# Two attention and expert layers on one core: slot arithmetic in half steps, earlier first products, stores on ScalarE

## The chip, the cores and the metric

One core of a Trainium2 chip runs the whole program. The metric is the device time of one execution in microseconds.

## The reference, cut to what matters

`x` holds 32 batches of 112 rows of 256 numbers, the context 32 batches of 375 rows. Layer L0 attends to the context with 8 heads of 128, then each row goes to 8 of 64 experts and through a shared block. Layer L1 attends again and has a feed-forward block of 8 experts, 2 to a row. The change lies in L0.

```python
x = x + tanh(g_xattn[0]) * L0_xattn(ctx, layernorm(x), ...)
def L0_ffn(z):
    shared = silu(z @ sh_gate_w) * (z @ sh_up_w) @ sh_down_w
    topk_idx, w = route(z, router_w, e_bias)      # 8 of 64, in 4 of 8 groups
    o = (silu(z @ gate_w[e]) * (z @ up_w[e])) @ down_w[e]   # of each chosen expert e
    return shared + sum over the chosen of w * o
x = x + tanh(g_ffn[0]) * L0_ffn(layernorm(x))
```

## The kernel before, in words

Each engine has a list of its own, written out by hand, and waits on semaphores. `attention_and_grouped_ffn` holds the first three stages. A product in full precision is made of three matmuls (`mm3`, lines 74 to 76) of high and low parts; ScalarE makes the high part by a copy, VectorE or GpSimd the low part by a subtraction.

**Setup** (lines 248 to 362). SP loads the K part of Wkv, Wq, the V part of Wkv and Wo, each 1 MB. ScalarE issues ten small loads and the router, waits for all eleven, takes tanh of two gates and then makes the high parts of twelve turned pairs of weights. TensorE waits for the same eleven (line 335), turns the biases (line 336), then the pairs (line 345). VectorE copies the turned biases (line 306) and makes the low parts (line 310). Behind the pairs come high and low parts of the biases, of bv (L296, L316) and of Wo (L298, L319), and with them TensorE folds the biases (`bvo_ps`, `bqk_ps`) and the weights.

**Attention** works two batches at a time in a pipeline (`attention_pipeline`); its last steps, for routing, run over into the next block.

**Shared stage** (line 1140 on). 7 blocks of 512 rows times 4 slices of the shared weights give 28 products p. For each, TensorE does `gate_up(p)` and `down(p - 1)`; ScalarE does the Silu (L1298) and the high part of h (L1302); VectorE does the product of gate and up (L1387), up to p = 13 the low part of h (L1258; GpSimd after that), and `add(p - 1)` (L1327) into X. Between these, VectorE does the routing of the last four batches: `choose`, `place` (from L866 on), and counts tiles at p = 5 to 7. Ahead of the loop stand: on SP the loads of the weights (`load_w`), of the turned rows `zT_raw` (`load_zT`, six of seven) and then a step that, among others, stores the turned rows of batches 28 and 29 (line 483), the slots and weights of the pair before, reads back a batch of normalised rows (line 494) and stores the last normalised rows, for which it waits (line 497); on ScalarE `high_rows` (L1285), `turned_rows` (L602, waits for that store) and `odds_of` (L608); on VectorE `choose`, `low_rows` (L1317) and `place`; on TensorE `rows_turn`, `logits` and `ranks` (lines 1085 to 1089). GpSimd scatters the normalised rows to the slots of their experts (L540). At the end SP waits for the places of the tiles, writes them out (L1235), fills the end of each expert's region with zeros (64 DMAs, L1240), reads the places back (L1243) and stores X in seven parts, each as its last `add` is done (L1246).

**Routed stage** (`routed_experts`). 176 tiles of 256 slots, each with its expert's weights (384 KB) and rows (256 KB) loaded and results (256 KB) stored by SP. Four of each buffer. For tile b an engine's step also works on tiles ahead and behind: TensorE turns the rows of b + 1, does `down` for b - 2 and gate and up for b; ScalarE does high parts (L2428, L2433, L2442) and the Silu (L2438); GpSimd the low part of the weights (L2414), then of h (L2418); VectorE the low part of the turned rows (L2472), the results' copy (L2477) and the product of gate and up (L2482). `steps` writes out the first 32 of these and loops over the rest by four, apart from the last few.

In the same stage VectorE rewrites the slot numbers of all 3584 rows, since the regions of the experts are packed. `move_slots(n)` is one step behind the product of tile n + 2: a copy (L2453), then for each of the 8 choices a comparison (L2460), a product (L2463) and a sum (L2465) over [112, 32 x 64] numbers, and a subtraction (L2458). 26 steps in 26 tiles, each behind the one before by a semaphore. The result is stored after the last tile.

After these come the strided attention, and softmax routing with dense experts.

## Time and profile before

| | us |
|---|---|
| median of three runs (2791.02 to 2799.6) | 2793.45 |
| the profiled execution | 2795.61 |
| its span | 2793.9 |
| setup, until the first latent rows | 0 to 60 |
| attention | 60 to 1279 |
| shared stage | 1291 to 1464 |
| routed stage | 1464 to 2018 |
| strided attention, softmax routing and dense experts | 2018 to 2794 |

A row of the timeline gives start and duration in us, the engine (PE is TensorE, PEld its weight load, DVE VectorE, ACT ScalarE, POOL GpSimd, SP the DMA issues of SyncE), line, operation and what it writes and reads; the bracket gives the idle time before it and what ended that. A DMA issue in the timeline lasts as long as the issue, not the transfer. The mean granted clock of TensorE is 0.939 of full speed.

### The profile page before, as it was taken

How to read it: one execution, taken by the hardware profiler on the slowest of the kernel's cores; microseconds unless marked ns; L12 is line 12 of the kernel's file. 1: busy time of each engine (PE TensorE's matmuls, PEld its weight loads, DVE VectorE, ACT ScalarE, POOL GpSimd, SP SyncE). 2: the span in 40 equal slices, each digit the busy share in tenths (PEclk: the TensorE clock that was granted, in tenths of full speed). 3: DMA queues.
4: the chain of work that ended last, by engine and by line, in shares of the span. 5: the costliest groups of instructions: out<-in, count | busy, mean ns of one | idle time of the engine just before them, and what ended most of it. 6: DMA issues, size and time to landing. Idle time of an engine off the chain costs nothing. (4 is left out here: it accounts for less than half of the span.)

```text
span 2793.9 us, 53477 instructions
## 1 busy us (share of the span) xinstructions
PE 2428.7 (87%) x15863; PEld 2194.9 (79%) x15863; DVE 1941.8 (70%) x5074; ACT 1161.5 (42%) x2503; POOL 1515.3 (54%) x1447
## 2 busy tenths in 40 slices
PE   4799999999999999995787899999778878669998
PEld 4699888888888888884676789988667666548887
DVE  3677888888888888884858855555456666555555
ACT  2344444444444444442224567677522222133332
POOL 0433455444555555544328988888777777323333
PEclk8899999999999999997999999999877787689999
DMA  2001111111111111115477799999744444300001
GB/s 83 24 22 30 45 45 49 55 54 54 57 57 49 52 52 57 53 46 169 132 238 239 258 314 321 320 315 319 252 132 123 128 132 128 104 23 12 12 10 53
DMA packets 251189, 322.77 MB, mean 116 GB/s; under 512 B 47308, under 2 KB 199208, under 8 KB 251080
## 3 DMA queue, kind: packets, MB, share of 16 engines
q1 hardware_dynamic: 216434, 254.48, 28.5%
q0 software_dynamic: 24576, 58.75, 6.9%
q10 hardware_dynamic: 10070, 8.17, 1.0%
q8 instruction: 57, 0.93, 0.1%
q14 instruction: 52, 0.43, 0.1%
HBM read 206.67 MB, written 114.64 MB: 115 GB/s over the span
## 5 line engine op out<-in xcount | busy, mean ns | idle before, releaser
L618 ACT ACTIVATE probs<-score_ps,nmax 128x487 f32<-128x487 f32 x224 | 149.7, 668 | 533.4 <-DVE nmax L732 533.4
L2414 POOL TENSOR_TENSOR r_w_lo<-r_w_raw,r_w_hi 128x768 fp32r<-128x768 f32 x176 | 325.4, 1849 | 69.4 <-ACT r_w_hi L2433 66.9
L540 POOL DMA_INDIRECT slots_in<-z_now,e_slot x256 | 251.0, 980 | 94.8 <-issue 83.6
L2060 POOL DMA_INDIRECT c_got<-slots_out,c_slot x256 | 252.1, 985 | 76.5 <-issue 68.6
L2472 DVE TENSOR_TENSOR r_xT_lo<-r_turn_ps,r_xT_hi 128x512 fp32r<-128x512 f32 x176 | 121.4, 690 | 160.8 <-ACT r_xT_hi L2428 160.8
L74 PE MATMUL fill_ps<-pT_hi,xn_hi 125*128 125x448 f32 (+1 forms) x512 | 191.6, 374 | 26.5 <-ACT e_odds L608 14.0
L74 PE MATMUL r_up_ps<-r_xT_hi,r_w_hi 128*128 128x256 f32 x704 | 200.8, 285 | 1.4 <-DVE r_xT_lo L2472 1.3
L75 PE MATMUL r_up_ps<-r_xT_lo,r_w_hi 128*128 128x256 f32 x704 | 199.7, 284 | 0.0
L76 PE MATMUL r_up_ps<-r_xT_hi,r_w_lo 128*128 128x256 f32 x704 | 199.6, 284 | 0.0
L1700 POOL TENSOR_TENSOR L_h_lo<-L_h,L_h_hi 128x512 fp32r<-128x512 f32 x70 | 90.7, 1296 | 192.1 <-ACT L_h_hi L1734 192.1
L74 PE MATMUL score_ps<-xT_hi,qk_hi 128*128 128x488 f32 x448 | 191.1, 427 | 0.0
L76 PE MATMUL fill_ps<-pT_hi,xn_lo 125*128 125x448 f32 (+1 forms) x512 | 186.9, 365 | 0.0
L75 PE MATMUL fill_ps<-pT_lo,xn_hi 125*128 125x448 f32 (+1 forms) x512 | 186.8, 365 | 0.0
L2433 ACT ACTIVATE r_w_hi<-r_w_raw 128x768 fp32r<-128x768 f32 x176 | 148.0, 841 | 62.8 <-DMA r_w_raw<-in_L_ffn_packed 61.6
L76 PE MATMUL score_ps<-xT_hi,qk_lo 128*128 128x488 f32 x448 | 173.7, 388 | 0.0
L75 PE MATMUL score_ps<-xT_lo,qk_hi 128*128 128x488 f32 x448 | 173.3, 387 | 0.0
L748 DVE TENSOR_TENSOR pT_lo<-turn_ps,pT_hi 125x512 fp32r<-125x512 f32 x224 | 152.9, 683 | 23.9 <-ACT pT_hi L611 23.3
L2418 POOL TENSOR_TENSOR r_h_lo<-r_h,r_h_hi 128x256 fp32r<-128x256 f32 x176 | 160.3, 911 | 8.3 <-ACT r_h_hi L2442 8.3
L74 PE MATMUL r_down_ps<-r_w_hi,r_h_hi 128*128 128x256 f32 x352 | 115.5, 328 | 54.8 <-POOL r_h_lo L2418 53.9
L743 DVE TENSOR_SCALAR probs<-probs,rinv 128x487 f32<-128x487 f32 x224 | 156.7, 700 | 8.1 <-DVE rinv L738 0.2
L979 PE MATMUL turn_ps<-ident_a,probs 128*125 128x128 f32 x896 | 138.2, 277 | 23.8 <-DVE probs L743 23.8
L1751 DVE SCALAR_TENSOR_TENSOR X<-L_down_ps,L_weight,X 128x256 f32<-128x256 f32 x280 | 116.2, 478 | 51.7 <-PE L_down_ps L76 51.7
(369 smaller groups left out, 8299.6 us busy)
## 6 DMA issues: line engine op xcount, KB each, us to landing
r_w_raw<-in_L_ffn_packed SPq DMA_DIRECT2D x176, 384.0 KB, 4.8
r_rows<-slots_in SPq DMA_DIRECT2D x176, 256.0 KB, 4.4
slots_out<-r_y SPq DMA_DIRECT2D x176, 256.0 KB, 4.8
slots_in<-s_zeros SPq DMA_DIRECT2D x64, 256.0 KB, 2.1
ctx_raw<-in_ctx SPq DMA_DIRECT2D x32, 375.0 KB
c_cT<-in_ctx_T SPq DMA_DIRECT2D x32, 368.0 KB, 3.4
slots_in<-z_now,e_slot POOLq DMA_INDIRECT x256, 2.5
c_got<-slots_out,c_slot POOLq DMA_INDIRECT x256, 2.7
```

The costliest lines, as they stand in the source:

```text
L74: nc.tensor.matmul(out, lh, rh, start=start, stop=False)
L75: nc.tensor.matmul(out, lh, rl, start=False, stop=False)
L76: return nc.tensor.matmul(out, ll, rh, start=False, stop=stop)
L540: nc.gpsimd.indirect_dma_start(out=xs, out_offset=bass.IndirectOffsetOnAxis(ap=slot[:, p, k:k + 1], axis=0), in_=z_now[p][:, :], in_offset ...
L618: nc.scalar.activation(probs[n][:, :], score_ps[:, n, 0:KEYS], ACT.Exp, bias=nmax[:, n:n + 1], accum_out=rowsum[:, n:n + 1]).then_inc(exp_ ...
L743: nc.vector.tensor_scalar(probs[n][:, :], probs[n][:, :], rinv[:, n:n + 1], None, MUL).then_inc(probs_done, 1)
L748: nc.vector.tensor_tensor(dst[1], src, dst[0].bitcast(F32), SUB).then_inc(done, 1)
L979: last = nc.tensor.transpose(turn_ps[0:MP, n, k * 128:(k + 1) * 128], probs[n][:, kc_col[k]:kc_col[k] + MP], ident[:, :])
L2060: nc.gpsimd.indirect_dma_start(out=got[p][k][:, :], out_offset=None, in_=ys, in_offset=bass.IndirectOffsetOnAxis(ap=slot_now[p][:, k:k + 1 ...
L2414: nc.gpsimd.tensor_tensor(lo[:, :], buf(w_raw, d)[:, :], hi[:, :].bitcast(F32), SUB).then_inc(w_done, 1)
L2418: nc.gpsimd.tensor_tensor(lo[:, :], buf(h32, b)[:, :], hi[:, :].bitcast(F32), SUB).then_inc(h_done, 1)
L2433: nc.scalar.activation(buf(w, d)[0][:, :], buf(w_raw, d)[:, :], ACT.Copy).then_inc(w_hi_done, 1)
```

## The change

Setup: TensorE turns the weight pairs first and waits for the small loads behind them; the tanh and the copy of the turned biases move behind the pairs too. Shared stage: the first `gate_up` comes ahead of the routing's products, `high_rows(1)` and `low_rows(1)` move up, SP does the step with the stores behind the first row load; the writing and reading back of the places and the stores of X go to ScalarE's queue. Routed stage: each comparison, product and sum is done in two halves of 16 batches, a step behind every second tile, so 50 steps over 100 tiles, and the first 104 steps of every engine are written out.

```diff
@@ setup
             @block.scalar
...
                 act.dma_start(router[:, :, :], routerT).then_inc(small_in, 16)
-                act.wait_ge(small_in, 16 * (len(small) + 1))
-                nc.scalar.activation(gate_f[:, :], gate_f[:, :], ACT.Tanh)
-                nc.scalar.activation(gate[:, :], gate[:, :], ACT.Tanh).then_inc(gate_ok, 1)
                 for g in range(N_PAIRS):
...
+                act.wait_ge(small_in, 16 * (len(small) + 1))
+                nc.scalar.activation(gate_f[:, :], gate_f[:, :], ACT.Tanh)
+                nc.scalar.activation(gate[:, :], gate[:, :], ACT.Tanh).then_inc(gate_ok, 1)
                 act.wait_ge(bias_ok, 1)
             @block.vector
-                dve.wait_ge(turned, 1)
-                nc.vector.tensor_copy(biasT[:, :], biasT_ps[:, 0:2 * H]).then_inc(bias_ok, 1)
                 for g in range(N_PAIRS):
...
+                dve.wait_ge(bias_mm, 1)
+                nc.vector.tensor_copy(biasT[:, :], biasT_ps[:, 0:2 * H]).then_inc(bias_ok, 1)
                 dve.wait_ge(bias_ok, 1)
             @block.tensor
                 pe.wait_ge(ident_ok, 2)
-                pe.wait_ge(small_in, 16 * 11)
-                nc.tensor.transpose(biasT_ps[:, 0:2 * H], bias_rows[:, :], ident[0:2 * H, 0:2 * H])
                 for g in range(N_PAIRS):
...
                     last.then_inc(turned, 1)
+                pe.wait_ge(small_in, 16 * 11)
+                nc.tensor.transpose(biasT_ps[:, 0:2 * H], bias_rows[:, :], ident[0:2 * H, 0:2 * H]).then_inc(bias_mm, 1)
                 pe.wait_ge(lo_ok, N_WO)
@@ shared stage, SP
                 load_w(0)
-                for b in range(NBLK - 1):
+                load_zT(0)
+                step((NB + 1) % 2, near(NB + 1, NB))
+                for b in range(1, NBLK - 1):
                     load_zT(b)
                 load_w(1)
-                step((NB + 1) % 2, near(NB + 1, NB))
...
-                sp.wait_ge(places_ok, 1)
-                with nc.allow_non_contiguous_dma(reason="one number from each partition"):
-                    sp.dma_start(places.rearrange("j p -> p j"), place_i[:, :]).then_inc(places_out, 16)
                 sp.wait_ge(ends_ok, 1)
...
-                sp.wait_ge(places_out, 16)
-                sp.dma_start(tile_place[0:1, :], places.rearrange("(o j) p -> o (j p)", o=1)).then_inc(places_in, 16)
-                for j in range(NBLK):
-                    sp.wait_ge(added, (NE - 1) * NBLK + j + 1)
-                    sp.dma_start(out_v[:, B * j:B * (j + 1), :], X[:, B * j:B * (j + 1), :]).then_inc(x_stored, 16)
-                sp.wait_ge(places_in, 16)
                 sp.wait_ge(filled, 16 * NR)
                 sp.wait_ge(slots_stored, 16 * NB)
-                sp.wait_ge(x_stored, 16 * NBLK)
@@ shared stage, ScalarE
+                def store(j):
+                    act.wait_ge(added, (NE - 1) * NBLK + j + 1)
+                    act.dma_start(out_v[:, B * j:B * (j + 1), :], X[:, B * j:B * (j + 1), :]).then_inc(x_stored, 16)
...
                 high_rows(0)
+                high_rows(1)
                 turned_rows(pairs[1])
                 odds_of(pairs[1])
-                high_rows(1)
                 for p in range(POS):
...
+                    if p == 10:
+                        act.wait_ge(places_ok, 1)
+                        with nc.allow_non_contiguous_dma(reason="one number from each partition"):
+                            act.dma_start(places.rearrange("j p -> p j"), place_i[:, :]).then_inc(places_out, 16)
+                    if p == 13:
+                        act.wait_ge(places_out, 16)
+                        act.dma_start(tile_place[0:1, :], places.rearrange("(o j) p -> o (j p)", o=1)).then_inc(places_in, 16)
+                    if p >= POS - NBLK + 2:
+                        store(p - (POS - NBLK + 2))
+                for j in range(NBLK - 2, NBLK):
+                    store(j)
+                act.wait_ge(places_in, 16)
+                act.wait_ge(x_stored, 16 * NBLK)
@@ shared stage, VectorE
+                low_rows(1)
                 for r in (1, 2):
                     place(pairs[0], r, first)
-                low_rows(1)
                 for p in range(POS):
@@ shared stage, TensorE
+                gate_up(0)
                 rows_turn(pairs[1], None, None)
                 logits(pairs[1], None)
                 ranks(pairs[0], None)
...
-                    gate_up(p)
+                    if p:
+                        gate_up(p)
@@ routed_experts
-        MOVES = 3 * TOP + 2
+        HALVES, APART = 2, 2
+        MOVES = 3 * TOP * HALVES + 2
+        KNOWN = 2 + APART * MOVES + 2
...
-            for off in range(-2, 30):
+            for off in range(-2, KNOWN - 2):
                 at(0, off)
-            with eng.Fori(0, (NT - 32) // 4) as i:
-                for off in range(30, 34):
+            with eng.Fori(0, (NT - KNOWN) // 4) as i:
+                for off in range(KNOWN - 2, KNOWN + 2):
                     at(i, off)
...
-                k, part = divmod(n - 1, 3)
+                k, part = divmod(n - 1, 3 * HALVES)
+                part, half = divmod(part, HALVES)
+                rows_now = slice(half * NB // HALVES, (half + 1) * NB // HALVES)
+                each_row = [Q, NB // HALVES, NR]
...
-                    last = V.tensor_tensor(hit[:, :, :], hit[:, :, :], less[:, :].unsqueeze(1).broadcast_to(EACH_ROW), MUL)
+                    last = V.tensor_tensor(hit[:, rows_now, :], hit[:, rows_now, :], less[:, :].unsqueeze(1).broadcast_to(each_row), MUL)
...
-                    if b.first(2 + MOVES) and not b.first(2):
-                        move_slots(b.off - 2)
+                    if b.first(2 + APART * MOVES) and not b.first(2) and b.off % APART == 0:
+                        move_slots((b.off - 2) // APART)
```

## Rows read from the trace of the kernel before

**Rows 1.** Windows view, two calls: us, each engine's busy (x instructions), PEclk, DMA share, GB/s
```profile
1312.60:1384.00 71.40, 54.15 (x267) 44.82 (x267) 59.85 (x203) 20.96 (x32) 33.88 (x32) 0.89 0.44 127
1384.00:1458.60 74.60, 71.48 (x415) 62.99 (x413) 45.44 (x97) 21.72 (x36) 19.92 (x15) 1.00 0.73 242
...
1481.00:1583.30 102.30, 74.71 (x581) 69.05 (x580) 101.54 (x105) 50.30 (x105) 95.45 (x53) 1.00 0.70 234
1583.30:2009.70 426.40, 398.77 (x3238) 383.49 (x3237) 245.87 (x445) 297.04 (x588) 372.04 (x294) 1.00 0.95 313
```

**Rows 2.** Timeline, setup: start us, us, engine, line, out<-in, [idle before <-releaser]
```profile
2.30 0.96 SPq L257 DMA_DIRECT2D wo_raw<-in_L_xattn_Wo  x1
...
10.14 1.28 ACT L288 ACT_TABLE_LOAD   x1 [10.14 <-issue]
...
29.28 0.94 ACT L296 ACTIVATE bv_hi<-biasT 128x896 fp32r<-128x896 f32 x1
30.12 1.90 ACT L298 ACTIVATE wo_hi<-wo_raw 128x2048 fp32r<-128x2048 f32 x1
...
20.32 0.26 PE L336 MATMUL biasT_ps<-ident_a,bias_rows 16*128 16x16 f32 x1 [20.32 <-DMA router_a<-in_L_ffn_routerT]
...
34.39 0.55 PE L74 MATMUL bvo_ps<-wo_hi,bv_hi 128*112 128x256 f32 x1 [5.75 <-DVE wo_lo L319]
...
32.05 2.29 DVE L319 TENSOR_TENSOR wo_lo<-wo_raw,wo_hi 128x2048 fp32r<-128x2048 f32 x1 [0.64 <-ACT wo_hi L298]
```

**Rows 3.** DMA view, 0 to 60 us: issues, KB each, median us from issue to landing
```profile
wkv_raw<-in_L_xattn_Wkv SPq DMA_DIRECT2D x2, 1024.0 KB, 13.4
...
wo_raw<-in_L_xattn_Wo SPq DMA_DIRECT2D x1, 1024.0 KB, 17.7
```

**Rows 4.** Timeline, start of the shared stage, by engine
```profile
1298.54 0.59 SPq L483 DMA_DIRECT2D zT_rows<-zT  x1
...
1310.05 0.54 ACT L602 ACTIVATE zT<-fill_ps 128x448 f32<-128x448 f32 x1 [11.68 <-DMA zT_rows<-zT]
...
1312.64 0.77 PE L74 MATMUL s_gate_ps<-s_zT_hi,s_w_hi 128*128 128x512 f32 x1
...
1298.41 1.23 DVE L1317 TENSOR_TENSOR s_zT_lo<-s_zT_raw,s_zT_hi 128x1024 fp32r<-128x1024 f32 x1 [0.65 <-ACT s_zT_hi L1285]
...
1312.87 0.29 DVE L866 TENSOR_TENSOR e_rank<-fill_ps,e_next_slot 112x128 f32<-112x128 f32 x1 [8.63 <-PE fill_ps L1089]
...
1316.60 0.69 DVE L1387 TENSOR_TENSOR s_h<-s_gated,s_up_ps 128x512 f32<-128x512 f32 x1 [1.02 <-PE s_up_ps L76]
```

**Rows 5.** Timeline of SP's DMA issues, end of the shared stage
```profile
1376.25 73.87 SPq L1240 DMA_DIRECT2D slots_in<-s_zeros  x64
...
1450.58 8.42 SPq L1246 DMA_DIRECT2D x<-s_X  x7
```

**Rows 6.** Groups by form: engine, line, shapes, count; busy us, mean ns; idle before, releaser
```profile
L2463 DVE TENSOR_TENSOR r_hit<-r_hit,less 112x2048 f32<-112x2048 f32 x8 | 24.7, 3091 | 0.0
...
L2465 DVE TENSOR_REDUCE r_moved<-r_hit 112x32 f32<-112x2048 f32 x8 | 18.2, 2274 | 0.0
...
L2418 POOL TENSOR_TENSOR r_h_lo<-r_h,r_h_hi 128x256 fp32r<-128x256 f32 x25 | 47.7, 1908 | 4.5 <-ACT r_h_hi L2442 4.5
...
L2418 POOL TENSOR_TENSOR r_h_lo<-r_h,r_h_hi 128x256 fp32r<-128x256 f32 x147 | 109.6, 746 | 0.7 <-ACT r_h_hi L2442 0.7
```

**Rows 7.** Timeline, routed stage: one moved tile, then one later tile
```profile
1509.75 2.27 DVE L2460 TENSOR_TENSOR r_hit<-r_slot_f,regions 112x2048 f32<-112x2048 f32 x1
...
1510.35 2.27 POOL L2418 TENSOR_TENSOR r_h_lo<-r_h,r_h_hi 128x256 fp32r<-128x256 f32 x1 [0.66 <-ACT r_h_hi L2442]
...
1587.90 0.69 DVE L2472 TENSOR_TENSOR r_xT_lo<-r_turn_ps,r_xT_hi 128x512 fp32r<-128x512 f32 x1 [0.97 <-ACT r_xT_hi L2428]
```

**Rows 8.** DMA view, 1482 to 1583 us: instruction queues, packets, MB, share
```profile
q8 instruction: 5, 0.08, 0.3%
q14 instruction: 4, 0.03, 0.1%
```

More of the change, by code:

```diff
@@ L231, in attention_and_grouped_ffn @@
             N_CONSTS = 2 * len(xT) + 1
-            every_ok = sem("every_ok")
+            every_ok, bias_mm = sem("every_ok"), sem("bias_mm")
             def turned_pair(g):
@@ L1197, in _ @@
                 step = sync_parts(sp)
-                x_v, out_v = ((a if len(a.shape) == 2 else a.rearrange("b q d -> (b q) d")).rearrange("(t p) d -> p t d", p=128)
-                              for a in (x1, x_out))
+                x_v = (x1 if len(x1.shape) == 2 else x1.rearrange("b q d -> (b q) d")).rearrange("(t p) d -> p t d", p=128)
                 def load_zT(b):
@@ L1275, in _ @@
                 _, normed, turned_rows, odds_of = scalar_parts(act)
+                out_v = (x_out if len(x_out.shape) == 2 else x_out.rearrange("b q d -> (b q) d")).rearrange("(t p) d -> p t d", p=128)
+                def store(j):
+                    act.wait_ge(added, (NE - 1) * NBLK + j + 1)
+                    act.dma_start(out_v[:, B * j:B * (j + 1), :], X[:, B * j:B * (j + 1), :]).then_inc(x_stored, 16)
                 def high_weights(e):
@@ L2367, in steps @@
                 at(0, off)
-        assert NT % 4 == 0
+        assert NT % 4 == 0 and KNOWN % 4 == 0 and NT > KNOWN
         @block.sync
@@ L2459, in move_slots @@
                 elif n and part == 0:
-                    last = V.tensor_tensor(hit[:, :, :], slot_f[:, :, k:k + 1].broadcast_to(EACH_ROW),
-                                           regions[:, :].unsqueeze(1).broadcast_to(EACH_ROW), ALU.is_ge)
+                    last = V.tensor_tensor(hit[:, rows_now, :], slot_f[:, rows_now, k:k + 1].broadcast_to(each_row),
+                                           regions[:, :].unsqueeze(1).broadcast_to(each_row), ALU.is_ge)
                 elif n and part == 1:
-                    last = V.tensor_tensor(hit[:, :, :], hit[:, :, :], less[:, :].unsqueeze(1).broadcast_to(EACH_ROW), MUL)
+                    last = V.tensor_tensor(hit[:, rows_now, :], hit[:, rows_now, :], less[:, :].unsqueeze(1).broadcast_to(each_row), MUL)
                 elif n:
-                    last = V.tensor_reduce(moved[:, :, k:k + 1].rearrange("q b a -> q (b a)"), hit[:, :, :], AX.X, ADD)
+                    last = V.tensor_reduce(moved[:, rows_now, k:k + 1].rearrange("q b a -> q (b a)"), hit[:, rows_now, :], AX.X, ADD)
                 last.then_inc(moving, 1)
```

## Prediction

> **What bounds the kernel now.** I first read the table of the span in 40 slices and cut it into stages. The edits lie in three of them: the setup (0 to 60 us), the shared stage (1291 to 1464 us) and the routed stage (1464 to 2018 us). The other stages run the same code before and after, so I give them no change.
>
> In the setup the view of waits and the timeline show TensorE doing nothing for 20.3 us. Its first instruction is the turn of the biases, and that waits for eleven small loads, the last of which is the router's [rows 2]. The reader should see two things there: everything that follows is one chain, and the large weights come in earlier or at the same time [rows 3].
>
> In the shared stage the timeline shows a hole ahead of the loop. SP issues the store of the turned rows at 1298.54, behind seven loads; ScalarE waits 11.68 us for it, VectorE 8.63 us for the ranks that hang on it [rows 4]. From 1312.6 to 1384 the loop goes at VectorE's pace (59.85 of 71.4 us busy, with short waits for ScalarE between), from 1384 on at TensorE's (71.48 of 74.6) [rows 1]. So what VectorE starts earlier, the stage ends earlier.
>
> In the routed stage two rates stand side by side. While the slots are moved, VectorE is busy 101.54 of 102.30 us and DMA at 0.70; afterwards DMA is at 0.95 and VectorE at 58% [rows 1]. VectorE bounds the first part, DMA the second. GpSimd's count gives the pace: 25 tiles in the 99 us of the first window, 3.96 us each; 147 in 422 us of the second, 2.87 us each [rows 6]. Twenty-six tiles at 1.09 us too much are 28 us.
>
> **Part 1, setup order.** The chain ahead of the first product of the folded biases runs: small loads, bias turn, copy, 0.94 us high part of bv, 1.90 us high part of Wo, 2.29 us low part, product at 34.39 [rows 2]. Today the twelve turned pairs and their copies stand between the first two links. After the change the pairs go first: the K, Q and V weights are issued ahead of Wo on the same queue, and 13.4 us from issue is the value shown for the former [rows 3], so V is in by about 16 us and its four pairs are done by about 19. Wo lands at 2.30 + 17.7 = 20.0 us, the small loads at 20.3 as before (their issues don't move). Then 20.3 + 0.26 turn + 0.6 for copy and small high part (estimate from 29.28 less what precedes it) + 0.94 + 1.90 + 2.29 = 26.3 us. Gain 34.4 - 26.3 = 8.1; I take 8.0. The two tanh go behind the copies, beside the bias turn and its copy, and cost nothing as long as they are shorter than these. The table load of 1.28 us now lies under the wait [rows 2]; if it landed behind the copies the gain is 6.7, and if V came as late as Wo it is about 5. Range 5 to 8.5.
>
> **Part 2, start of the shared stage.** The store of the turned rows, and the stores and the load that share its step, go past five row loads and one weight load; the five loads now stand behind SP's wait for the last normalised row, and behind three stores and a load of about 0.6 us of issue each, as the one in [rows 4]: some 2.4 us later. The first product hides that. That product can start when the low rows are done, 1298.41 + 1.23 = 1299.6, instead of 1312.64. It takes 3.9 us (1312.64 to 1316.6 less the wait's tail) [rows 4], 0.7 more as TensorE starts cold: until 1304.3. Then turn, copy, logits and ranks: 2.8 us from the copy to the ranks' reader [rows 4], and about 0.5 for the turn, as the store has long landed: 1307.5. The high and low parts of the second block of rows lie in this time on ScalarE and VectorE. ScalarE then needs the Silu table (1.28, the same price as [rows 2]) and the Silu (a copy as wide takes 0.54 [rows 4]), so VectorE's first product of gate and up starts at 1309.2 instead of 1316.60. Gain 7.4; I take 7.5. Between 4 (the second rows late by one landing) and 10 (the ranks not on the path). The rest of VectorE's list is unchanged, so the shift is carried to 1384 and then by TensorE to the end.
>
> **Part 3, stores and places on ScalarE.** SP is busy with 64 fills until 1450.1 and issues the seven X stores in 8.42 us only then; the last is issued 0.1 to 0.4 us after the last add [rows 5], so SP is not late but the seven pile up in front of the end. Spread over the last products, only the last is left: gain 1 us, between 0 and 2. ScalarE is busy 21.72 of 74.6 us there [rows 1], and each store's add is one step old, so its waits cost nothing. What stands behind them is the next Silu, with ScalarE idle for two thirds of each product. Without this part the fills, 73.87 us long, would have held the shift back; now they need not wait for the places either and start earlier by more than the shift.
>
> **Part 4, the slots.** 26 steps become 50 on every second tile, 48 of them half as long: 2.27 us becomes about 1.2, 3.09 about 1.6 [rows 6, 7] (half plus a fixed part of 0.1). The total grows slightly, about 65 us against 62, spread over 100 tiles. Two tiles at the later rate are 5.74 us. VectorE is 58% busy, so 2.4 us are free a pair, for 1.2 to 1.6. But place matters more than sum. The step stands between the product of gate and up and the next low rows, where VectorE idles 0.97 us [rows 7]; it overhangs by 0.2 or 0.6. And it holds GpSimd: a low part that takes 746 ns alone takes 1908 on average in the moved tiles, with one begun 0.6 us after a comparison, ending 0.6 us after it [rows 6, 7]. A half step ends 1.2 or 1.6 us after it begins, when GpSimd is mostly still in the low weights, so I expect 0 to 0.4 us. GpSimd's own work is 372.04 / 147 = 2.53 us a tile [rows 1, 6], 0.34 below the pace; DMA sets the pace and takes this up. Forecast: 28 us less 3 for jitter, so 25. If nothing of the overhang is taken up, 32 x 0.2 + 16 x 0.6 = 16 us are lost and the gain is 12. No more than 28.
>
> The straight code grows by 72 tiles on each engine. Nine instruction packets for 26 tiles [rows 8] make 25 more, about 0.3 MB; at 313 GB/s [rows 1] that is 1 us of DMA. Whether such a packet is late while DMA is full no row shows: zero at one end, 0.5 us each or 12 us at the other (the nearest short stall is of that size). I take 1.
>
> By the Trainium skill (Runtime: NRT & Kernel Launch, section "Instruction fetch mechanics") a taken branch outside the fetched window makes the engine wait for its code, so a loop costs more than straight code; no row here shows such a wait, and what it would make is the second rival.
>
> **Sum.** 8 + 7.5 + 1 + 25 - 1 = 40.5 us. The profiled execution took 2795.61 us (span 2793.9); that gives 2755.1. It stands 2.2 above the median of the three runs, 2793.45; against that, 2753.
>
> **The rivals.**
> 1. *The half steps cost their overhang.* For it: VectorE's step stands right in the chain of the hidden product, and the 0.34 us are a mean. Against: DMA is at 0.95. Gain of part 4 is 12 instead of 25: 2766. Chance 0.17.
> 2. *The later pace is not DMA's but the loop's.* 2.87 less 2.53 is 0.34 a tile, 1.4 us a turn of four tiles; 18 turns fewer would give 24 us more: 2729. Against: the DMA share of 0.95 [rows 1]. Chance 0.04. [...]
> 3. *The shared stage gives nothing back early.* The shift meets something that does not move: the scatters on GpSimd or X arriving late. Against: no wait of [rows 4] names GpSimd or X. Then 6 of the 7.5 us are missing: 2759. Chance 0.10.
> 4. *Slower: VectorE takes nothing in.* If each half step lengthens a tile by its whole length, in the tiles after the 26th as before it, part 4 costs 65 against today's 28: 37 us lost, less 16.5 of the other parts: 2793 + 20 = 2814. It decides from 0.9 us a step on (28 + 16.5 over 50). Against: today's whole steps of 2.4 us mean cost only 1.09. Chance 0.03.
> 5. *An edit does nothing.* If the small loads wait on something else in the setup, part 1 is missing: 2761. Chance 0.04.
>
> **How the numbers follow.** Forecast 0.62, its own range 2747 to 2759. The predicted time is 2753. The range reaches up to rival 1 and the low end of each part: 2743 to 2770. A measurement tells this kernel from no change at about 0.3%, 8 us. All cases but the fourth, and a few mixtures, gain more: faster 0.94, within 0.3% 0.02, slower 0.04.
>
> **What would show it.** TensorE's first turn at about 12 us or less and the bias product near 26; a first shared product near 1299.6 less 8, and its stage about 7.5 us shorter; the steps of the slots as 48 halves between 1.2 and 1.6 us, spread to tile 100; a pace near 2.87 from the first tiles on with DMA above 0.9; low parts on GpSimd at 0.7 to 1.2 us. Wrong, if the pace of the tiles up to 100 stays above 3.0, if it differs from that of the later ones by more than 0.1, or if the routed stage shrinks by less than 15 us.

## The result and the profile after

The kernel after takes 2775.22 us (median of 5 runs, 2773.35 to 2778.78) against 2794.16 for the kernel before (5 runs, 2791.02 to 2799.6): a ratio of 0.9933, 95% interval 0.9922 to 0.9944. That is 18.9 us faster where 40.5 were forecast, and 2775.2 lies above the range of 2743 to 2770. The profiled execution took 2775.22 us (span 2773.5), 20.4 less than that of before.

Where the 20.4 us lie can be read from one instruction, VectorE's copy of a tile's result in the routed stage: the first of the 176 starts at 1465.78 instead of 1481.06, the last at 1990.81 instead of 2009.66. So 15.3 us came before the routed stage (setup, shared stage and stores; 16.5 forecast), 3.6 in it (24 forecast, part 4 less its code), 1.5 behind it, where no edit lies. These are two single traces. The head of the shared stage lies 5 to 6 us apart between traces with the same code ahead of it (1282.29 to 1287.64 in those with the new setup; 1291.31, 1291.84 and 1297.58 in those with the old one), so the 15.3 is rough.

The 3.6 is itself a difference of two large numbers. From result 0 to result 24 (counted from 0) the kernel before takes 96.0 us and the one after 75.1, 20.9 less; from 24 to 96 they take 206.6 and 223.6, 17.0 more; the rest is equal within 0.4. What the first tiles gained, the next 72 gave back.

**Setup.** The timeline of after, to hold against [rows 2]:

```profile
10.11 1.28 ACT L290 ACT_TABLE_LOAD   x1 [10.11 <-issue]
...
21.71 0.93 ACT L296 ACTIVATE bv_hi<-biasT 128x896 fp32r<-128x896 f32 x1
22.55 1.89 ACT L298 ACTIVATE wo_hi<-wo_raw 128x2048 fp32r<-128x2048 f32 x1
...
24.48 2.29 DVE L319 TENSOR_TENSOR wo_lo<-wo_raw,wo_hi 128x2048 fp32r<-128x2048 f32 x1 [0.71 <-ACT wo_hi L298]
...
21.07 0.28 PE L347 MATMUL biasT_ps<-ident_a,bias_rows 16*128 16x16 f32 x1 [3.26 <-DMA router_a<-in_L_ffn_routerT]
...
26.83 0.56 PE L74 MATMUL bvo_ps<-wo_hi,bv_hi 128*112 128x256 f32 x1 [5.47 <-DVE wo_lo L319]
```

The reader should see the same chain as before, with the same durations, and without the turned pairs in it: from bias turn to product it now takes 5.8 us. The product comes at 26.83, against 26.3 forecast and 34.39 before. TensorE still waits 3.26 us for the router, but now the pairs are already done. In all fourteen traces with the new setup the product comes between 25.76 and 26.87. The table load stays hidden.

**Start of the shared stage**, to hold against [rows 4] and [rows 5]:

```profile
1286.15 0.57 SPq L483 DMA_DIRECT2D zT_rows<-zT  x1
...
1348.28 74.98 SPq L1237 DMA_DIRECT2D slots_in<-s_zeros  x64
...
1300.36 0.29 DVE L866 TENSOR_TENSOR e_rank<-fill_ps,e_next_slot 112x128 f32<-112x128 f32 x1 [1.56 <-PE fill_ps L1089]
...
1302.79 0.69 DVE L1395 TENSOR_TENSOR s_h<-s_gated,s_up_ps 128x512 f32<-128x512 f32 x1
...
1298.49 0.54 ACT L602 ACTIVATE zT<-fill_ps 128x448 f32<-128x448 f32 x1 [2.61 <-PE fill_ps L1100]
...
1439.30 5.83 ACTq L1270 DMA_DIRECT2D x<-s_X  x3
...
1293.21 0.77 PE L74 MATMUL s_gate_ps<-s_zT_hi,s_w_hi 128*128 128x512 f32 x1 [20.77 <-DVE s_zT_lo L1325]
```

VectorE's wait for the ranks is 1.56 us instead of 8.63, ScalarE's for the turned rows 2.61 instead of 11.68. VectorE's first product of gate and up starts at 1302.79 instead of 1316.60: 13.8 us, of which 6.8 were there when the stage began (VectorE's statistics at its head start at 1285.04 against 1291.84), so 7.0 are the part's own. This distance, from the statistics to the first product of gate and up, is 17.2 to 18.3 us in the fourteen traces with the new start and 24.1 to 24.8 in the three with the old one. The last stores of X are issued by 1445.1, and the fills are out of SP's way by 1423.

**Routed stage**, the windows view (columns as in [rows 1]); first the three thirds of the straight code, then the loop:

```profile
1466.00:1573.00 107.00, 93.57 (x758) 89.47 (x757) 86.57 (x121) 67.40 (x137) 98.61 (x70) 1.00 0.90 288
1573.00:1680.00 107.00, 94.16 (x763) 90.11 (x762) 86.05 (x121) 68.20 (x139) 98.03 (x69) 1.00 0.93 298
1680.00:1787.00 107.00, 94.35 (x760) 89.84 (x759) 82.37 (x121) 67.98 (x138) 96.36 (x71) 1.00 0.93 296
1850.00:1957.00 107.00, 100.75 (x817) 96.54 (x816) 62.10 (x113) 73.95 (x149) 93.99 (x75) 1.00 0.97 317
```

VectorE no longer fills the stretch in which the slots are moved (about 80% busy, not 99%), as intended. But the busiest engine there is now GpSimd: 98.6 of 107 us in the first third, though it handles fewer instructions than in the loop. DMA moves 288 to 298 GB/s, not 317. The groups by form, 1466 to 1790 us (columns as in [rows 6]), say why:

```profile
L2475 DVE TENSOR_TENSOR r_hit<-r_slot_f,regions 112x1024 f32<-112x1024 f32 x16 | 36.2, 2263 | 0.0
L2478 DVE TENSOR_TENSOR r_hit<-r_hit,less 112x1024 f32<-112x1024 f32 x16 | 35.8, 2236 | 0.0
L2480 DVE TENSOR_REDUCE r_moved<-r_hit 112x16 f32<-112x1024 f32 x16 | 19.4, 1215 | 0.0
...
L2426 POOL TENSOR_TENSOR r_w_lo<-r_w_raw,r_w_hi 128x768 fp32r<-128x768 f32 x104 | 192.3, 1849 | 28.0 <-ACT r_w_hi L2445 27.4
L2430 POOL TENSOR_TENSOR r_h_lo<-r_h,r_h_hi 128x256 fp32r<-128x256 f32 x105 | 109.3, 1041 | 0.0
```

A half sum takes 1.2 us as forecast. A half comparison and a half product, over as many elements, take 2.25: halving them took off little (the whole ones of before: 2.39 and 3.09 us on average from 1481 to 1583.3). One tile's timeline shows where the other microsecond is:

```profile
1547.64 1.85 POOL L2426 TENSOR_TENSOR r_w_lo<-r_w_raw,r_w_hi 128x768 fp32r<-128x768 f32 x1 [0.41 <-ACT r_w_hi L2445]
...
1548.21 2.36 DVE L2475 TENSOR_TENSOR r_hit<-r_slot_f,regions 112x1024 f32<-112x1024 f32 x1
...
1549.44 1.73 POOL L2430 TENSOR_TENSOR r_h_lo<-r_h,r_h_hi 128x256 fp32r<-128x256 f32 x1
...
1542.31 1.21 DVE L2480 TENSOR_REDUCE r_moved<-r_hit 112x16 f32<-112x1024 f32 x1
...
1543.55 0.75 POOL L2430 TENSOR_TENSOR r_h_lo<-r_h,r_h_hi 128x256 fp32r<-128x256 f32 x1
```

The comparison starts at 1548.21 in the middle of GpSimd's low weights (until 1549.49) and ends 1.08 us after them, at 1550.57. GpSimd's next instruction starts meanwhile and ends 0.60 us after the comparison, at 1551.17: 1.73 us for what takes 0.74 alone. The two engines work one after the other: 1.85 + 1.08 + 0.73 = 3.66 us. The tile results fit: each of the 32 tiles with a comparison or product in it takes 3.62 us or more (median 3.64), while the median tile without a step takes 2.58. With a half sum (the last two rows) nothing of the kind happens: such a tile has a median of 2.66.

The same 3.6 us can be read on VectorE, though. In another such tile it works without a gap, and from one result's copy to the next, 1590.26 to 1593.88, it takes 3.62:

```profile
1590.26 0.68 DVE L2492 COPY r_y<-r_down_ps 128x512 f32<-128x512 f32 x1
1590.85 0.41 DVE L2497 TENSOR_TENSOR r_h<-r_gated,r_up_ps 128x256 f32<-128x256 f32 x1
1591.18 2.17 DVE L2475 TENSOR_TENSOR r_hit<-r_slot_f,regions 112x1024 f32<-112x1024 f32 x1
1593.28 0.68 DVE L2487 TENSOR_TENSOR r_xT_lo<-r_turn_ps,r_xT_hi 128x512 fp32r<-128x512 f32 x1
1593.88 0.68 DVE L2492 COPY r_y<-r_down_ps 128x512 f32<-128x512 f32 x1
```

The comparison's wait makes VectorE's round longer as well as GpSimd's, and which of the two holds the tile the trace does not say.

For the comparisons below, the **pace** is the mean distance between VectorE's copies of the results of tiles 24 to 96. For after these two rows give it: (1764.54 - 1540.92) / 72 = 3.106 us a tile. In the kernel before it is 2.870, with all but the last two of its 26 steps done by then.

```profile
1540.92 0.68 DVE L2492 COPY r_y<-r_down_ps 128x512 f32<-128x512 f32 x1
...
1764.54 0.68 DVE L2492 COPY r_y<-r_down_ps 128x512 f32<-128x512 f32 x1
```

### The profile page after: what moved, and what is told of

It is laid out like the page before. It is cut to its first block and busy times, and to the rows that moved or that the text cites. A ratio compares the mean times of both kernels' runs of the same rounds, so it can differ in the third digit from the quotient of the medians.

```text
span 2773.5 us, 52890 instructions
## 1 busy us (share of the span) xinstructions
PE 2426.6 (87%) x15863; PEld 2194.5 (79%) x15863; DVE 1965.4 (71%) x5098; ACT 1156.5 (42%) x2503; POOL 1513.6 (55%) x1447
## 5 line engine op out<-in xcount | busy, mean ns | idle before, releaser
L748 DVE TENSOR_TENSOR pT_lo<-turn_ps,pT_hi 125x512 fp32r<-125x512 f32 x224 | 152.9, 683 | 24.0 <-ACT pT_hi L611 23.4
L979 PE MATMUL turn_ps<-ident_a,probs 128*125 128x128 f32 x896 | 138.3, 277 | 24.1 <-DVE probs L743 24.1
```

Source lines behind the costliest of these rows:

```text
L748: nc.vector.tensor_tensor(dst[1], src, dst[0].bitcast(F32), SUB).then_inc(done, 1)
L979: last = nc.tensor.transpose(turn_ps[0:MP, n, k * 128:(k + 1) * 128], probs[n][:, kc_col[k]:kc_col[k] + MP], ident[:, :])
```

## The experiments

Three theories for the routed stage. **A**: a step with two operands in SBUF and GpSimd's subtractions, which read SBUF, exclude each other. **B**: any step is in the way of VectorE's next low part. **C**: the 104 tiles of straight code are slow in themselves. The time of a run is compared as a ratio to runs of the kernel before on the same chip, whose medians were 2794.0 to 2796.0.

| label | what it is | us | ratio (95%) | first to last result | pace |
|---|---|---|---|---|---|
| s1_slots_alone | before + part 4 | 2791.37 | 0.9987 (0.9978 to 0.9996) | 523.6 | 3.123 |
| s2_no_slots | before + parts 1 to 3 | 2782.39 | 0.9949 (0.9931 to 0.9967) | 531.3 | 2.902 |
| s3_reduces | after, sums for all steps | 2765.32, one run | | 516.5 | 3.019 |
| s4_tables_psum | after, tables in PSUM | 2767.43 | 0.9895 (0.9878 to 0.9912) | 515.9 | 2.997 |
| s5_no_moves | after, no steps | 2761.84 | 0.9878 (0.9861 to 0.9895) | 509.1 | 3.007 |
| s6_long_straight | s2, 104 straight tiles | 2787.89 | 0.9977 (0.9964 to 0.9989) | 541.8 | 3.031 |
| s7_vector_straight | after, straight on VectorE alone | 2778.41 | 0.9936 (0.9919 to 0.9952) | 526.1 | 3.151 |
| s8_psum_vector_straight | s4 and s7 together | 2756.45 | 0.9864 (0.9847 to 0.9880) | 511.1 | 2.950 |
| s9_setup_alone | before + part 1 | 2785.93 | 0.9967 (0.9955 to 0.9979) | 529.5 | 2.912 |
| s10_shared_alone | before + parts 2, 3 | 2789.31 | 0.9980 (0.9971 to 0.9989) | 530.0 | 2.904 |
| s11_quarters_psum | s8, quarters behind each tile | 2761.17 | 0.9869 (0.9853 to 0.9885) | 508.3 | 2.934 |
| s12_quarters_sbuf | s7, quarters behind each tile | 2768.35 | 0.9905 (0.9890 to 0.9920) | 517.6 | 3.019 |
| s13_tensor_straight | s8, TensorE straight too | 2763.23 | 0.9880 (0.9862 to 0.9899) | 511.0 | 2.980 |
| s14_others_straight | s8, ScalarE, GpSimd straight too | 2757.88 | 0.9866 (0.9849 to 0.9884) | 507.0 | 2.926 |
| s15_after_again | after | 2779.79 | 0.9933 (0.9917 to 0.9950) | 526.8 | 3.143 |

### The parts by themselves

s1 is the kernel before with the changed routed stage, s2 the kernel after with that of before; s9 and s10 take the setup and the shared stage alone.

> The kernel before with part 4 alone (half steps of the slots behind every second tile, 104 tiles of straight code). Setup and shared stage stay as before. If the parts add up, the routed stage is shorter by what the trace after shows, 3.6 us from the first to the last tile result: 2794.2 - 3.6 = 2790.6. If part 4 lost its gain only in company with the other parts (stores or fills that reach into it), it shows here: 2769 or less, with the 25 us that were forecast.

> The kernel after with the routed stage of before (whole steps behind each tile, 32 tiles of straight code); setup, shared stage and stores stay changed. If the parts add up: first tile result at 1465.8 as after, 15.3 us ahead of before, and 2794.2 - 15.3 = 2778.9. My forecast for the three parts was 16.5. If the earlier fills or stores had cost the routed stage something, its first 26 tiles would go slower than the 3.96 us of before.

> The kernel before with the setup order alone (part 1). The trace after shows the product of the folded biases 7.6 us earlier, but VectorE's statistics at the head of the shared stage only 6.8 earlier; the forecast said 8.0. If the attention stages pass it on: 2794 - 7 = 2787. If part of it is lost to a wait for data later on: 2790 or more.

> The kernel before with the shared stage alone (parts 2 and 3: first products and row store up, stores and places on ScalarE). The trace after shows the stage 8.7 us shorter from the normalisation to the first load of the routed stage: 2794 - 8.5 = 2785.5. If the shift is given back by the next stage: 2790.

Part 4 alone is worth 3.6 us (0.13%, interval 0.04 to 0.22), so its gain was not lost to the company of the others. Parts 1 to 3 together are worth 14.3 (0.0051 of 2796). In s2 the first result comes at 1468.58, 2.8 us later than in after; as the first results of kernels with these three parts lie anywhere from 1462.1 to 1468.6, this says nothing. Between first and last result s1 takes 5.0 us less than before, and s2 2.7 more. The setup alone gives 0.33% = 9.2 us (5.9 to 12.6), the shared stage 0.20% = 5.6 (3.1 to 8.1), less than the 8.5 expected, which lies just outside the interval. Its one trace, of its fastest execution (2784.03), has the first result 9.9 us early. Whether a later stage gives part of this back, as the second branch of the expectation has it, is open. The parts add up: 0.33 + 0.20 + 0.13 = 0.66%, against 0.67 measured for after.

### Steps with one operand from SBUF

s3 replaces the comparison and the product by the half sum. It leaves out the moving of the slots (they are only scaled into range), so the last gather reads other rows.

```
-    last = V.tensor_tensor(hit[:, rows_now, :], slot_f[...], regions[...], ALU.is_ge)
+    last = V.tensor_reduce(moved[...], hit[:, rows_now, :], AX.X, ADD)
-    last = V.tensor_tensor(hit[:, rows_now, :], hit[...], less[...], MUL)
+    last = V.tensor_reduce(moved[...], hit[:, rows_now, :], AX.X, ADD)
```

> The kernel after, each half comparison and half product of the slots replaced by the half sum (one operand from SBUF, 1.2 us); the slots are not moved, but scaled into range, so the last gather reads other rows. Theory A (a step with two operands in SBUF first waits for GpSimd's low weights, then holds its low rows, so each of the 32 such steps lengthens GpSimd's round by 1.05 us): all steps take 1.21 us, GpSimd's h_lo 0.74, the pace of the first 104 tiles falls from 3.10 to 2.9, first to last tile result from 525.0 to 505 us. Theory B (the step is in the way of VectorE's next low part, whatever it is): steps of 1.21 us as well, yet the pace falls little, to 3.05 at most 15% of the way. Theory C (the straight code of 104 tiles, or its fetch under a full DMA, is slow): pace stays at 3.1, 525 us.

s4 keeps the whole computation and only moves the two tables of 64 numbers to PSUM:

```
+    tables_ps = st.enter_context(nc.psum_tensor("r_tables_ps", [128, 512], F32))
+    regions_ps, less_ps = tables_ps[0:Q, 0:NR], tables_ps[0:Q, NR:2 * NR]
...
+    V.tensor_copy(regions_ps, regions[:, :])
+    V.tensor_copy(less_ps, less[:, :])
...
-    regions[:, :].unsqueeze(1).broadcast_to(each_row), ALU.is_ge)
+    regions_ps.unsqueeze(1).broadcast_to(each_row), ALU.is_ge)
```

(and the same for `less` in the product).

> The kernel after with the two small tables of the moves (the regions' starts and what each is to lose) copied once to PSUM, so each half comparison and half product has one operand in SBUF and one in PSUM; the arithmetic is the same. Theory A: these steps take 1.1 to 1.2 us instead of 2.26 and 2.24, GpSimd's h_lo 0.74 instead of 1.04 on average, the pace of the first 104 tiles is 2.9, and the time is 2775.2 - 20 = 2755. Theory B: the step still stands between the product and the next low part: 2770 to 2775. Theory C: 2775. If operands in PSUM don't change which port is taken: 2775, with steps of 2.2 us.

The groups of s4 by form, 1466 to 1770 us, with GpSimd's two below:

```profile
L2484 DVE TENSOR_REDUCE r_moved<-r_hit 112x16 f32<-112x1024 f32 x16 | 19.4, 1214 | 0.0
L2479 DVE TENSOR_TENSOR r_hit<-r_slot_f,r_tables_ps 112x1024 f32<-112x1024 f32 x16 | 19.4, 1214 | 0.0
L2482 DVE TENSOR_TENSOR r_hit<-r_hit,r_tables_ps 112x1024 f32<-112x1024 f32 x16 | 19.4, 1213 | 0.0
...
L2428 POOL TENSOR_TENSOR r_w_lo<-r_w_raw,r_w_hi 128x768 fp32r<-128x768 f32 x101 | 186.9, 1850 | 46.0 <-ACT r_w_hi L2447 45.0
L2432 POOL TENSOR_TENSOR r_h_lo<-r_h,r_h_hi 128x256 fp32r<-128x256 f32 x102 | 76.2, 747 | 0.8 <-ACT r_h_hi L2456 0.8
```

And one tile of it, as above for after:

```profile
1549.45 1.84 POOL L2428 TENSOR_TENSOR r_w_lo<-r_w_raw,r_w_hi 128x768 fp32r<-128x768 f32 x1 [1.16 <-ACT r_w_hi L2447]
...
1550.02 1.22 DVE L2479 TENSOR_TENSOR r_hit<-r_slot_f,r_tables_ps 112x1024 f32<-112x1024 f32 x1
...
1551.25 0.73 POOL L2432 TENSOR_TENSOR r_h_lo<-r_h,r_h_hi 128x256 fp32r<-128x256 f32 x1
```

The same comparison, begun as before 0.57 us into GpSimd's low weights, now takes 1.22 us and holds nothing: h_lo takes 0.73. That is theory A in every duration. The time fell from 0.9933 to 0.9895, 10.6 us (about 5 to 16 with both intervals; 9.1 between first and last result); expected were 20. Theory A's mechanism holds and half of its price: the pace stops at 3.00, not at 2.9, and s3 stops at the same place (3.019; 516.5 us from first to last result, where 505 was expected). Something else holds it there. And s4 takes the wait off both engines at once, so it does not say whether GpSimd's round or VectorE's held the tiles of after.

By the Trainium skill (SBUF — State Buffer, section "Who interferes with whom") a VectorE instruction with two inputs in SBUF and a GpSimd instruction that reads SBUF lock each other out for a whole instruction; a VectorE instruction with at most one such input, outside the two-port modes, does not, and a reduction never does on this chip. The traces agree in all three: 2.26 us for the comparison, 1.21 with a table in PSUM, 1.21 for the sum.

### What is left: steps or straight code

s5 leaves the 48 half steps out (work left out: the slots aren't moved). s6 lengthens the straight code of s2 and nothing else:

```
-            for off in range(-2, 30):
+            for off in range(-2, 102):
...
-            with eng.Fori(0, (NT - 32) // 4) as i:
-                for off in range(30, 34):
+            with eng.Fori(0, (NT - 104) // 4) as i:
+                for off in range(102, 106):
```

> The kernel after with the 48 half steps left out (only the first copy and one scaling of the slots at the end remain, so the last gather reads other rows); the 104 tiles of straight code stay. It asks what holds the pace at 3.0 when no step takes a port. If straight code is what slows the rest (30 instruction packets in 300 us, DMA at 306 GB/s against 317): pace 3.0 up to tile 104, first to last tile result 514 us or more. If the steps of 1.21 us still do it through VectorE: pace 2.88, 505 us.

> The kernel with the routed stage of before (whole steps behind the first 26 tiles), its straight code lengthened from 32 to 104 tiles on the four compute engines, and nothing else. Straight code costs: tiles 32 to 104 go at 3.0 instead of 2.89, and the time is 8 to 9 us above the same kernel with 32 tiles (2782). Straight code is free: no difference. If loops were the dearer form, as the Trainium skill says of taken branches, it would be some us faster.

Without any step the pace in straight code is 3.007, the same as with all steps in s4. So theory B is out as what holds the pace at 3.0: 48 steps of 1.21 us on VectorE cost nothing that the pace shows. They may not be free, though: from first to last result s5 takes 509.1 us, between the two expectations (514 or more, and 505) and 6.8 less than s4, of which 4.0 lie in the first 24 tiles; by the ratios it is 4.7 us less, with intervals that overlap.

Straight code alone makes 3.031 out of 2.902, and 2787.89 us out of 2782.39 (ratios 0.9977 and 0.9949, 7.8 us, roughly 2 to 14 with both intervals). The traces are clearer than the times: the four kernels with whole steps and 32 straight tiles (before, s2, s9, s10) have paces of 2.870 to 2.912 and take 528.6 to 531.3 us from first to last result, s6 takes 541.8. So theory C holds beside A. The DMA view of both, 1590 to 1740 us, s2 first:

```profile
DMA packets 35737, 47.66 MB, mean 318 GB/s; under 512 B 2493, under 2 KB 29090, under 8 KB 35737
...
q1 hardware_dynamic: 35737, 47.66, 97.3%
```

```profile
DMA packets 34165, 45.78 MB, mean 305 GB/s; under 512 B 2379, under 2 KB 27787, under 8 KB 34149
...
q1 hardware_dynamic: 34149, 45.57, 94.3%
q8 instruction: 9, 0.15, 0.4%
q14 instruction: 7, 0.06, 0.1%
```

Sixteen instruction packets take 0.5% of the DMA engines' time and yet the data queue's share falls by 3 points. In s2, which is in its loop here, there is no such packet in this stretch. The lower rate is not by itself the reason for the slower pace: the same bytes per tile at 3.031 instead of 2.902 us give it too (0.957 of the rate; 305 / 318 is 0.959). Where the time goes, the view of waits says: in these 150 us ScalarE waits 23.4 us for the weights' loads in s6 against 16.2 in s2, about 0.14 us a tile. That would be the whole difference, but the same wait lies anywhere from 15.6 to 19.3 in the seven kernels whose TensorE is in its loop here and whose pace no exclusion holds (before, s2, s8, s9, s10, s11, s14), and from 18.8 to 23.4 in the five in straight code (s3, s4, s5, s6, s13). It leans towards later loads; why they would be late is open.

### Both causes taken away

`steps` takes the number of straight tiles per engine; only VectorE, which alone has steps that differ from tile to tile, keeps 104:

```
-        def steps(eng, step):
+        def steps(eng, step, KNOWN=32):
...
-            steps(dve, step)
+            steps(dve, step, KNOWN)
```

> The kernel after, with 104 tiles of straight code on VectorE alone; TensorE, ScalarE and GpSimd loop after 32 tiles. The steps are the same, with two operands in SBUF. If the straight code costs through its fetch, most of it is TensorE's (40 instructions a tile against VectorE's 3 or 4): 3 to 8 us faster than after, 2769. If GpSimd's port is all that holds the pace there: 2775.

> Both: tables in PSUM, and straight code on VectorE alone. If the port and the code are the two causes, the pace is 2.89 from the first tiles on, first to last tile result 506 us, and the time 2767.4 - 10 = 2757. If the code is free: 2767.

s7 does not repeat s6's gain: 0.9936 is after's own ratio. The 3 to 8 us expected did not come. It seems that as long as the tiles with a comparison or product take 3.6 us, shorter code frees nothing. With the exclusion gone as well, s8 takes 2756.45 us, 0.9864: 8.7 us below s4 (2 to 15 with both intervals), 19.3 below after (14 to 25) by the ratios. It beats both kernels. Between first and last result the two steps are smaller: 525.0 or 526.8 in after, 515.9 in s4, 511.1 in s8, so 14 to 16 us of the 19.3 are seen in the routed stage itself. The pace of 2.950 is not the 2.89 expected either; what keeps it above the 2.870 to 2.912 of the kernels in their loops, 3 to 6 us over the 72 tiles, no run shows. Of the 9 instruction packets on q8 none is left:

```profile
DMA packets 35055, 46.77 MB, mean 312 GB/s; under 512 B 2445, under 2 KB 28534, under 8 KB 35052
...
q1 hardware_dynamic: 35052, 46.75, 97.2%
q14 instruction: 3, 0.02, 0.0%
```

### Quarter steps

Both with straight code on VectorE alone, with `HALVES, APART = 4, 1` and 104 known tiles; the tables in PSUM or in SBUF.

> Tables in PSUM, straight code on VectorE alone, and quarter steps behind every tile in place of half steps behind every second. A quarter step of 0.65 us fits into the 0.97 us for which VectorE idles ahead of each low part, a half step of 1.21 stands out by 0.24. If that overhang is what keeps the first 104 tiles at 2.95 against 2.90: 4 us faster than with halves, 2752. If it is taken up by the wait for DMA: 2756.

> The same with the tables in SBUF (straight code on VectorE alone, quarter steps behind every tile). Theory A (port): each quarter comparison and product waits for the end of GpSimd's low weights and then holds GpSimd for its own 0.55 us, so two tiles of three take 2.58 + 0.55 = 3.13 at least; pace 3.05 to 3.15 over the first 104 tiles, about 2770. Theory B (VectorE's overhang): the quarters fit in the idle time, pace 2.90, 2752 as with the tables in PSUM.

s11 (0.9869) can't be told from s8 (0.9864): the 0.24 us by which a half step stands out of the idle time cost nothing that the time shows. s12 is 10 us slower than s11 (4 to 16), with the same number and size of steps; only the place of the tables differs. So it is the exclusion that costs, not the steps as such. It does not separate the two engines, as the quarters, with their wait in them, no longer fit into VectorE's idle 0.97 us. Its pace of 3.019 lies below A's 3.05 to 3.15. Its groups by form, 1470 to 1750 us:

```profile
L2475 DVE TENSOR_TENSOR r_hit<-r_slot_f,regions 112x512 f32<-112x512 f32 x32 | 51.9, 1622 | 0.0
L2478 DVE TENSOR_TENSOR r_hit<-r_hit,less 112x512 f32<-112x512 f32 x32 | 50.5, 1578 | 0.0
...
L2480 DVE TENSOR_REDUCE r_moved<-r_hit 112x8 f32<-112x512 f32 x29 | 19.7, 679 | 0.0
```

A quarter with two operands in SBUF takes 1.6 us against 0.68: nearly 1 us of it is the wait for GpSimd, whatever the step's size. The smaller the step, the larger the share that is waiting.

### Which engine's straight code

> Tables in PSUM, 104 tiles of straight code on VectorE and TensorE; ScalarE and GpSimd loop after 32. If the straight code costs through TensorE's 40 instructions a tile: back to what all four engines cost, pace 3.00 in tiles 24 to 96, ratio to the kernel before 0.9895. If not: 2.95 and 0.9864, as with VectorE alone.

> Tables in PSUM, 104 tiles of straight code on VectorE, ScalarE and GpSimd; TensorE loops after 32. If TensorE's code is the cost: pace 2.95, ratio 0.9864. If any engine's straight code costs the same: some 3.00 and 0.989.

> The kernel after, unchanged, on the same chip as the two others: ratio 0.9933 as measured. Its pace in tiles 24 to 96, 3.106 in the one trace, says how far the paces of two executions of one kernel lie apart; I expect 0.03 or less.

The kernel after repeats its ratio of 0.9933; its pace is 3.143 this time, so two executions of one kernel lie 0.037 apart. Against that, TensorE's straight code (2.980, 0.9880) leans towards the price and ScalarE's and GpSimd's (2.926, 0.9866) to none, and TensorE's brings the nine packets on q8 back. The traces of the other runs fall the same way: the five kernels with 104 straight tiles on TensorE in which the exclusion plays no part there (s3, s4, s5, s6, s13) have paces of 2.980 to 3.031 and nine packets on q8 from 1590 to 1740, the seven with 32 (before, s2, s8, s9, s10, s11, s14) have 2.870 to 2.950 and none. But the intervals of the times overlap, s13 is not as slow as s4 (0.9895), and 2.950 and 2.980 are closer than two executions of one kernel. That TensorE's code is the larger part is likely, not shown. Nor is it shown by what the instruction packets, 0.5% of DMA time, would make the loads late, or whether it is the packets at all.

## Why the prediction was wrong

**Part 1, setup: right.** 8.0 forecast, 7.6 at the product, 9.2 (interval 5.9 to 12.6) by s9. The 0.5 us that the product is late against the forecast is the router's landing, 21.05 instead of 20.3. At the head of the shared stage 6.8 are left in the one trace; the 0.8 in between is less than the 5 us by which that head moves between traces with the same code ahead of it.

**Part 2 and part 3: right in the trace, perhaps too large in the time.** 7.5 and 1 forecast. The first product of gate and up is 7.0 us earlier by the part's own doing; from there to the first routed load the shift grows from 13.8 to 15.5 us, so the stage with its stores gives 8.7, against 8.5. By s10 they are worth 5.6 together (3.1 to 8.1), less than the sum of the two. Part 3 was not run alone. The 0.7 us for a cold TensorE is borne out roughly: the first product takes 4.9 us (1293.21 to 1298.1) instead of 3.9, with the granted clock at 0.50, the lower of its two levels, in its first 3.2 us, after 20.8 us of waiting.

**Part 4: the failed step.** It read: "A half step ends 1.2 or 1.6 us after it begins, when GpSimd is mostly still in the low weights, so I expect 0 to 0.4 us." The first half of the sentence was true of the sums only, and the conclusion was the wrong way round. That GpSimd is in the low weights then doesn't spare it; it makes the step wait for them, and then the step holds GpSimd for its own 1.08 us. The step and the two subtractions of a tile then take 1.85 + 1.08 + 0.73 = 3.66 us in a row, where 2.87 was forecast for a tile, and VectorE's own round in that tile is as long. Over the 105 tiles h_lo takes 109.3 us, 31 more than at 746 ns each, so about 1 us for each of the 32 comparisons and products, on an engine whose own work of 2.53 us a tile left 0.34 x 104 = 35 us to the pace of DMA. "DMA sets the pace and takes this up" was the second error: on paper it fits, but all 32 tiles with such a step took 3.62 us or more, and the pace came out at 3.106, not 2.87. That the pieces of 1 us and the waits for DMA do not cover each other because both come unevenly is an argument; no run tests it.

The rows had said so. In [rows 6] the product of whole size took 3091 ns and the sum of the same size 2274, with no reason in the arithmetic; the missing 0.82 us is the wait for GpSimd. Three more rows of before show it:

```profile
1507.86 1.84 POOL L2414 TENSOR_TENSOR r_w_lo<-r_w_raw,r_w_hi 128x768 fp32r<-128x768 f32 x1 [0.17 <-ACT r_w_hi L2433]
...
1512.58 1.84 POOL L2414 TENSOR_TENSOR r_w_lo<-r_w_raw,r_w_hi 128x768 fp32r<-128x768 f32 x1
...
1513.48 3.09 DVE L2463 TENSOR_TENSOR r_hit<-r_hit,less 112x2048 f32<-112x2048 f32 x1
```

The product begins 0.94 us before GpSimd's low weights end and takes 3.09; the comparison of [rows 7] begins at 1509.75, just after the low weights before it have ended (1509.70), and takes 2.27. I read the 1908 ns of h_lo as VectorE holding GpSimd, and never asked what GpSimd does to VectorE. Half of 3.09 was taken as 1.6; it was (3.09 - 0.82) / 2 + 1.05 = 2.2.

**The straight code: mis-sized.** Forecast 1 us, between 0 and 12. s6 measures 7.8 us beside whole steps (roughly 2 to 14). In after as it stands the code is hidden behind the exclusion (s7 against after: nothing), and it comes out as soon as that is gone: 8.7 us between s4 and s8. So the two causes together are worth 19.3 us (14 to 25), but taken away one at a time 10.6 and 0. Part 4 with its code fell short by 20.4 us (24 - 3.6); the two causes cover that within the intervals, by the ratios, and 14 to 16 of it by first and last result. The 3 us "for jitter" in the sum came from no row.

**The rivals.** None was this. Rival 1 gave the overhang of steps of 1.2 and 1.6 us as the cost. At that size it is not seen: s11 is no faster than s8, and s5 has the pace of s4. The overhang that after really had, 1.3 us with the wait in it, goes together with GpSimd's hold in every run, so its own share is open. Rival 2 (the loop is the dearer form) is refuted by s6 with the sign turned: the loop was the cheaper one. By the Trainium skill (Runtime: NRT & Kernel Launch, section "Instruction fetch mechanics") a taken branch stalls where its target lies outside the fetched window, and straight code streams mostly hidden. Here the condition of the first did not occur, as the loop of four tiles showed no instruction packet in 150 us (s2); and the second did not hold, as straight code cost 0.13 us a tile (s6). Rivals 3 and 5 did not occur. Rival 4 had the nearest form, a step that lengthens its tile by nearly its own length; over 50 steps it cost 0.47 each ((3.106 - 2.87) x 100 / 50, with the straight code in it), not the 0.9 from which it would have turned the sign.

**The range** was too narrow at its upper end: part 4 was bounded by the overhang, 12, but it gave 3.6. Of the signs named beforehand all three of being wrong came: a pace of 3.106 in the tiles up to 96 (above 3.0), 0.22 above that of the later ones (2.883 from result 110 to 170; more than 0.1), and a routed stage shorter by 3.6 us (less than 15).

## What to carry to other kernels

Before an instruction is cut in two, compare it with another of the same size on the same engine: where it takes longer without reason, look at what ran beside it when it began; the difference here was a wait, and the wait did not halve. A two-operand step of VectorE that runs beside GpSimd's reads of SBUF is worth trying with one operand in PSUM; two tables of 64 numbers there were worth 10.6 us here. And give only the engine whose instructions differ from tile to tile the straight code; that was worth another 8.7 us, but only once the exclusion was gone (0 before): where two causes overlap, what one is worth depends on whether the other still stands.

## What the runs showed of the hardware that was not expected

- A comparison or product of VectorE with both operands in SBUF does not start its work while a GpSimd subtraction that reads SBUF runs, and holds the next one until it ends: 2.26 us for 1.21 us of work, 0.74 us of GpSimd stretched to 1.73.
- 104 tiles of straight code in place of 32, under a DMA share of 0.95 and more, cost 7.8 us (s6; roughly 2 to 14), with 16 instruction packets in 150 us, the data rate down from 318 to 305 GB/s and 7.2 us more of waiting for the weights' loads.
- A quarter of such a step takes 1.6 us instead of 0.68: the wait of about 1 us did not shrink with the size (s12, s11).
- Between two executions of one kernel the pace of the routed stage differed by 0.037 us a tile (3.106 and 3.143), and the time of the kernel before ranged from 2789.2 to 2803.8 us over the runs beside the experiments.
